# Residual stream by channel through two attention layers, one load of the image, and group means by 32x32 block turns and sums on VectorE

## The edit

The residual stream stays by channel in x0T through L0 and L1, updated in place. xin, x1, x2 by token, x1b and the loads of x by token go. The columns of ones go: the sums are taken before the division (`sum0_out` on VectorE for L0, the accumulator output of `exp1` for L1), the exponentials are divided on VectorE (`p0_scaled`, `p1_scaled`), and `p0t` and `p1t` wait for that. o0 and o1 give their output by channel. `x1t`, `gm1`, `gm2`, `x1b_out`, `bias_wide2` and the mean matrices go; `moments` and `normalised` read SBUF. The group mean is made by four VectorE instructions. x2t stays, turns x2b and writes the second half of the PSUM bank into whose first half `ont` writes; `onc` copies both. Biases are columns instead of rows repeated over partitions. All five orders are written anew; store(0) stands behind spread(6, 0).

```diff
-    (("mean1", P), ("w1_q", C), ... ("w1_o", C), ("bo_wide", C), ("gamma_wide", C)),
-    (("mean2", P), ("w2_q", C), ("w2_k", C), ("w2_v", C), ("b_out_wide", C), ("w2_o", C)),
+    (("w1_q", C), ... ("w1_o", C), ("gamma_wide", C)),
+    (("w2_q", C), ("w2_k", C), ("w2_v", C), ("w2_o", C)),
...
 def o0
-                mm(bank[b][:, 0:TILES * (C + 1)], p0T(i), gw_all[:, i % SLOTS].rearrange("p u c -> p (u c)"), ...
+                for u in range(TILES):
+                    last = mm(bank[b][:, u * P:(u + 1) * P], gw_all[:, i % SLOTS, u, :], p0T(i), start=True, stop=True)
...
 def o1
-                for u in range(TILES):
-                    for m in range(TILES):
-                        last = mm(bank[b][:, u * (C + 1):(u + 1) * (C + 1)], p1T(i)[:, m, u * P:(u + 1) * P],
-                                  v1_all[:, i % SLOTS, m, :], start=(m == 0), stop=(m == TILES - 1))
+                for m in range(TILES):
+                    last = mm(bank[b][:, 0:TOK], v1_all[:, i % SLOTS, m, :], p1T(i)[:, m, :],
+                              start=(m == 0), stop=(m == TILES - 1))
...
 def x2t
-                pe.wait_ge(s["x2"], i + 1)
+                pe.wait_ge(s["x2b"], i + 1)
+                    last = tr(bank[b][:, TOK + u * P:TOK + (u + 1) * P], x2b(i)[:, u * P:(u + 1) * P], ident)
...
+            def sum0_out(i, *marks):
+                dve.wait_ge(s["p0"], i + 1)
+                v.tensor_reduce(sum0(i), p0(i), AX.X, ALU.add).then_inc(s["sum0"], 1)
+            def p0_scaled(i, *marks):
+                dve.wait_ge(s["inv0"], i + 1)
+                v.tensor_tensor(p0(i), p0(i), inv0(i).unsqueeze(2).to_broadcast((P, TILES, POOLED)), ALU.mult)
 def x1_out
-                for u in range(TILES):
-                    last = v.scalar_tensor_tensor(out=x1(i)[:, u, :], in0=bank[home["o0", i]][...],
-                                                  scalar=inv0(i)[:, u:u + 1], in1=xin(i)[:, u, :], ...
+                v.tensor_tensor(x0T(i), bank[home["o0", i]][:, 0:TOK], x0T(i), ALU.add)
 def moments
-                v.bn_stats(bn[layer - 1](i), bank[home[f"x{layer}t", i]][:, 0:TOK])
+                v.bn_stats(bn[layer - 1](i), x0T(i))
+            def turned(i, layer, *marks):
+                dve.wait_ge(s[f"ms{layer}"], i + 1)
+                v.transpose(mvT[layer - 1](i), mv[layer - 1](i))
+            def group_sum(i, layer, *marks):
+                dve.wait_ge(s[f"mvT{layer}"], i + 1)
+                v.tensor_reduce(sumT[layer - 1](i), mvT[layer - 1](i).rearrange("p (k n) -> p k n", n=n), AX.X, ALU.add)
+            def group_scaled(i, layer, *marks):
+                dve.wait_ge(s[f"sumT{layer}"], i + 1)
+                v.tensor_scalar(gT[layer - 1](i), sumT[layer - 1](i), 1.0 / n, None, ALU.mult)
+            def turned_back(i, layer, *marks):
+                dve.wait_ge(s[f"gT{layer}"], i + 1)
+                v.transpose(gm[layer - 1](i), gT[layer - 1](i).unsqueeze(2).to_broadcast((P, 32 // n, n)))
 def normalised
-                v.tensor_scalar(xn[k](i), x[:, 0:TOK], x[:, TOK:TOK + 1], rstd[k](i), ALU.subtract, ALU.mult)
+                v.tensor_scalar(xn[k](i), x0T(i), gm[k](i)[:, 0:1], rstd[k](i), ALU.subtract, ALU.mult)
+            def p1_scaled(i, *marks):
+                dve.wait_ge(s["inv1"], i + 1)
+                v.tensor_tensor(p1(i), p1(i), inv1(i).unsqueeze(2).to_broadcast((P, TILES, TOK)), ALU.mult)
 def x2_out
-                for u in range(TILES):
-                    last = v.scalar_tensor_tensor(out=x2(i)[:, u, :], in0=bank[home["o1", i]][...], scalar=inv1(i)[:, u:u + 1],
-                                                  in1=x1b(i)[:, u, :], op0=ALU.mult, op1=ALU.add)
+                v.scalar_tensor_tensor(out=x0T(i), in0=bank[home["o1", i]][:, 0:TOK], scalar=bo1[:, :], in1=x0T(i),
+                                       op0=ALU.add, op1=ALU.add)
...
 def onc
-                copy(onT(i), bank[home["ont", i]][:, 0:TOK])
+                copy(onT(i), bank[home["x2t", i]][:, :])
 def exp1
-                              bias=nb1(i)[:, u:u + 1])
+                              bias=nb1(i)[:, u:u + 1], accum_out=sum1(i)[:, u:u + 1])
```

More of the change, by code:

```diff
@@ L1107, in x1_out @@
                 after(marks)
[L1108 to L1114 removed]
+                dve.wait_ge(s["o0"], i + 1)
@@ L1259, in _ @@
[L1259 to L1261 removed]
+            pool0(0); pool0(1); scale_w0(); nmax0_out(0); pool0(2); sum0_out(0); inv0_out(0); p0_scaled(0)
+            nmax0_out(1); pool0(3); sum0_out(1); nmax0_out(2); x1_out(0); inv0_out(1); moments(0, 1); p0_scaled(1)
@@ new lines, in _ @@
+            moments(2, 1); normalised(1, 1); mean(2, 1); inv1_out(0); p1_scaled(0); turned(2, 1); inv0_out(3)
+            mlp_folded(); group_sum(2, 1); nmax1_out(1); p0_scaled(3); group_scaled(2, 1); sum0_out(4)
+            turned_back(2, 1); variance(2, 1); inv0_out(4); variance_eps(2, 1); x2_out(0); p0_scaled(4); moments(0, 2)
+            normalised(2, 1); mean(0, 2); sum0_out(5); inv1_out(1); p1_scaled(1); x1_out(3); turned(0, 2)
+            moments(3, 1); group_sum(0, 2); mean(3, 1); group_scaled(0, 2); inv0_out(5); turned_back(0, 2)
@@ new lines, in _ @@
+            group_scaled(4, 1); variance_eps(1, 2); nmax1_out(3); turned_back(4, 1); nmax2_out(0, 1, 0)
+            variance(4, 1); normalised(1, 2); variance_eps(4, 1); x2_out(2); moments(2, 2); normalised(4, 1)
+            mean(2, 2); nmax2_out(0, 1, 1); turned(2, 2); inv1_out(3); group_sum(2, 2); p1_scaled(3)
+            group_scaled(2, 2); x1_out(5); turned_back(2, 2); variance(2, 2); variance_eps(2, 2); nmax1_out(4)
+            nmax0_out(7); normalised(2, 2); nmax2_out(1, 1, 0); sum0_out(6); moments(5, 1); nmax2_out(1, 1, 1)
@@ new lines, in _ @@
+            inv0_out(6); p0_scaled(6); mean(5, 1); x2_out(3); turned(5, 1); group_sum(5, 1); group_scaled(5, 1)
+            inv1_out(4); turned_back(5, 1); moments(3, 2); variance(5, 1); variance_eps(5, 1); p1_scaled(4)
+            mean(3, 2); x1_out(6); normalised(5, 1); moments(6, 1); turned(3, 2); nmax2_out(1, 0, 0); mean(6, 1)
+            group_sum(3, 2); nmax2_out(1, 0, 1); group_scaled(3, 2); turned(6, 1); sum0_out(7); turned_back(3, 2)
+            variance(3, 2); group_sum(6, 1); variance_eps(3, 2); nmax1_out(5); normalised(3, 2); nmax2_out(2, 1, 0)
@@ new lines, in _ @@
+            inv0_out(7); group_scaled(6, 1); nmax2_out(2, 1, 1); x2_out(4); turned_back(6, 1); variance(6, 1)
+            variance_eps(6, 1); inv1_out(5); p1_scaled(5); normalised(6, 1); moments(4, 2); p0_scaled(7); oinv_out(0)
+            on_out(0); mean(4, 2); x3_out(0); x1_out(7); turned(4, 2); moments(7, 1); group_sum(4, 2); nmax1_out(6)
+            mean(7, 1); turned(7, 1); group_sum(7, 1); group_scaled(4, 2); turned_back(4, 2); nmax2_out(2, 0, 0)
+            group_scaled(7, 1); turned_back(7, 1); variance(7, 1); variance(4, 2); variance_eps(4, 2)
```

443 lines of the change are left out of this document (196 added, 247 removed).

## The program it belongs to

```
L0: theta, phi, g = projections of x to 16, 16, 64 channels; phi and g max-pooled 2x2 (64 of 256 tokens stay)
    x1 = x + 0.7 * (softmax(theta phi^T) g) w_o + b          # softmax over 64 pooled tokens
L1: xn = groupnorm(x1, 32 groups of 4 channels)              # mean and variance over 256 tokens x 4 channels
    x2 = x1 + softmax(q k^T / sqrt(128)) v w_o + b_o         # one head, 256 x 256
L2: xn = groupnorm(x2, 16 groups of 8 channels)
    x3 = x2 + attention(xn, 8 heads of 16) w_out + b_out
L3: out = x3 + Hartley transform, two small layers by blocks with ReLU and soft threshold, transform back
```

## The kernel as it stood

| | |
|---|---|
| runs of the kernel before | 162.05, 162.05, 164.85 us, median 162.05 |
| the profiled execution | 161.73 us, its span 159.9 us |
| instructions | 3806 |
| busy: PE, PEld, DVE | 152.9, 117.0, 102.3 us |
| busy: ACT, POOL | 106.7, 53.1 us |
| granted TensorE clock | 1.00 in every stretch |
| DMA | 5.50 MB, 4.08 MB read from HBM |

### One profiled run, no edit

One profiled execution on the slowest core, in us unless ns is written; L12 is line 12 of the kernel. 1 busy time (PEld: TensorE's weight loads), 2 busy tenths in 40 slices (PEclk: granted clock), 3 DMA queues, 4 the chain that ended last, 5 costly groups with the idle time before them and its releaser, 6 DMA issues.

```text
span 159.9 us, 3806 instructions
## 1 busy us (share of the span) xinstructions
PE 152.9 (96%) x1437; PEld 117.0 (73%) x1437; DVE 102.3 (64%) x257; ACT 106.7 (67%) x245; POOL 53.1 (33%) x128
## 2 busy tenths in 40 slices
PE   7999999998999999999999999999999999999992
PEld 4787978877877767977576867567577675668992
DVE  0448778888978677658986656747685571225543
ACT  3669668757287656877357776675856778776970
POOL 6566886624802632643001125022004000024300
PEclk9999999999999999999999999999999999999999
DMA  5996000000000000000000000000002001000003
GB/s 151 239 365 264 6 2 0 2 4 0 0 0 8 0 0 4 4 0 4 0 4 6 4 0 4 3 7 0 0 3 75 0 4 37 0 4 0 21 16 131
DMA packets 3233, 5.50 MB, mean 34 GB/s; under 512 B 400, under 2 KB 2320, under 8 KB 3216
## 3 DMA queue, kind: packets, MB, share of 16 engines
q1 hardware_dynamic: 2928, 5.05, 9.5%
q10 hardware_dynamic: 288, 0.21, 0.4%
HBM read 4.08 MB, written 1.05 MB: 32 GB/s over the span
## 4 chain that ended last, share of the span: by engine, by line
PE 85%; DMA 4%; ACT 3%; DVE 2%; POOL 2%; issue 1%; SPq 1%; DVEq 0%
PE psum L692 11%; PE psum L703 10%; PE psum L671 9%; PE psum L619 5%; PE psum L599 5%; DMA tab<-in_weights 4%; PE psum L744 3%; PE psum L730 3%; PE psum L773 3%; PE psum L647 3%; PE psum L581 2%; PE psum L714 2%; PE psum L655 2%; PE psum L590 2%; PE psum L765 2%; PE psum L766 2%
## 5 line engine op out<-in xcount | busy, mean ns | idle before, releaser
L1181 DVE TENSOR_REDUCE nmax<-psum 128x4 f32<-128x1024 f32 x32 | 38.1, 1218 | 12.2 <-PE psum L671 12.1
L954 ACT ACTIVATE pT<-psum 128x1024 f32<-128x1024 f32 x32 | 31.7, 1022 | 9.1 <-PE psum L692 9.0
L692 PE MATMUL psum<-qk 32*128 32x256 f32 (+1 forms) x256 | 18.3, 400 | 0.3 <-ACT vaug_all L941 0.3
L671 PE MATMUL psum<-qk 16*128 16x256 f32 (+1 forms) x256 | 18.1, 397 | 0.3 <-ACT vaug_all L941 0.3
L703 PE MATMUL psum<-pT,vaug_all 128*32 128x256 f32 x256 | 17.1, 385 | 0.0
L365 POOL COPY zE<-zE 128x17 f32<-128x17 f32 x8 | 1.6, 199 | 40.6 <-ACT zE L970 40.6
L671 PEld LDWEIGHTS psum<-qk 16*128 16x128 f32 (+1 forms) x256 | 11.7, 184 | 4.5 <-issue 1.2
L692 PEld LDWEIGHTS psum<-qk 32*128 32x128 f32 (+1 forms) x256 | 11.6, 184 | 4.0 <-DVE nmax L1181 1.1
L429 POOL TENSOR_SCALAR nb<-nmax,e 128x1 f32<-128x1 f32 x16 | 5.8, 373 | 25.7 <-DVE nmax L1156 24.9
L359 POOL TENSOR_TENSOR rstd<-vare,half 128x1 f32<-128x1 f32 x16 | 8.8, 558 | 8.2 <-DVE vare L1139 8.1
L703 PEld LDWEIGHTS psum<-pT,vaug_all 128*32 128x32 f32 x256 | 6.7, 109 | 6.3 <-issue 2.0
(11 more groups left out here) (163 smaller groups left out, 352.7 us busy)
## 6 DMA issues: line engine op xcount, KB each, us to landing
out<-x SPq DMA_DIRECT2D x8, 128.0 KB, 2.0
tab<-in_weights SPq DMA_DIRECT2D x1, 708.0 KB, 9.5
tab<-in_weights SPq DMA_DIRECT2D x1, 640.0 KB, 5.7
x0T<-in_xT SPq DMA_DIRECT2D x4, 128.0 KB, 3.1
xin<-in_x SPq DMA_DIRECT2D x2, 256.0 KB, 7.4
x0T<-in_xT_rest SPq DMA_DIRECT2D x1, 512.0 KB, 7.7
xin<-in_x SPq DMA_DIRECT2D x1, 512.0 KB, 8.7
tab<-in_weights SPq DMA_DIRECT2D x1, 384.0 KB, 8.4
```

What stands on the lines that cost most here:

```text
L671: last = mm(bank[(b0, b1)[j // 2] + j % 2][:, u * TOK:(u + 1) * TOK], at[:, u, 0, :], at[:, :, 1, :], start=True, stop=True)
L692: last = mm(bank[(b0, b1)[j // 2] + j % 2][:, m * TOK:(m + 1) * TOK], at[:, m, 1, :], at[:, :, 0, :], start=True, stop=True)
L954: go(pT[g](i)[:, 2 * k:2 * k + 2].rearrange("p j m t -> p j (m t)"), pair(home["st", g, i][k]), ACT.Exp).then_inc(s["exp" + "EO"[g]], 1)
L1181: v.tensor_reduce(nmax2(i)[:, g, 2 * k:2 * k + 2, :], pair(home["sm", g, i][k]).rearrange("p j (u m) -> p j u m", u=TILES), AX.X, ALU.max, ...
```

## Forecast, written ahead of the run

TensorE and VectorE were taken as both nearly full before `ont`(0), TensorE alone behind. VectorE's 54.1 us at share 0.91 put `ont`(0) at 64.1; plus 94.5 behind and 1.8 around the span gave 160.4 us, range 155.3 to 167.

## Timing with the edit

New time over old: 0.9874, so faster.

The changed kernel takes 159.68 us (median; 159.53 to 161.2) against 162.05 for the kernel before on the same chip: ratio 0.9874, 95% interval 0.9829 to 0.9919. The forecast was 160.4 us and "within 2%", and that is where it lies. The parts of the sum behind it came out less well than the total.

What follows compares the result with a forecast made beforehand.

Steps and rivals of the forecast that it cites:

- within 2%: Whole kernel: the forecast case, 160.4 us, 1.0% faster than the median before; own range 158.8 to 163.5 us, chance 0.40.
- The sum of VectorE's work: VectorE ahead of `ont`(0): 47.6 us, less 6.4 removed or shortened, plus 12.95 added, gives 54.1 us.
- The share: VectorE's busy share of the stretch from 4.6 us to `ont`(0), taken at 0.91.
- TensorE's busy time: TensorE over the whole run: 5.5 us less, with net 7.0 us less ahead of `ont`(0); sign: under 150 us.
- `ont`(0): End of the front stretch: its start forecast at 64.1 us instead of 66.9; sign: between 60 and 68 us.
- what follows grows by 1.5: from 93.0 to 94.5 us: Stretch behind `ont`(0): TensorE work moved there lengthens it by 1.5 us, with equal stalls assumed.
- VectorE keeps up: Faster rival, front stretch: the new order fills VectorE to 0.97, `ont`(0) at 60.4, time 156.7 us; chance 0.36.
- Its new work is dearer: Slower rival, front stretch: VectorE becomes the bound with 60.0 us of work, time 166.8 us; chance 0.24.
- the rival's 2.4 us: Part of the slower rival: 14 divisions on VectorE each cost L1080's excess of 0.17 us more.
- The transfers matter: Rival, front stretch: if token loads had delayed it, about 1 us more gain, inside the range; no separate chance.
- Two machines: Premise: before `ont`(0) TensorE and VectorE are both nearly full; behind it TensorE alone counts.
- Small instructions: Each mean's four new VectorE instructions: 0.165 us each, 0.085 after overlap, 44 ahead of `on_out`(0), 3.7 us.

Runs made afterwards that it cites:

- transposes in front: Changed kernel plus 23 pairs of identity transposes on TensorE, all ahead of `ont`(0); 163.12 us, ratio 1.0057 to the kernel before.
- second profile: The changed kernel run and profiled once more with no edit; 159.54 us, ratio 0.9869 to the kernel before.
- transposes behind: Changed kernel plus the same 23 pairs of transposes on TensorE, nearly all behind `ont`(0); 164.14 us, ratio 1.0108 to the kernel before.
- memsets: Changed kernel plus an unused 256-column memset behind each of 16 norms on VectorE; 162.24 us, ratio 0.9993 to the kernel before.

## Review

### Why the prediction held, point by point

*The sum of VectorE's work held, in part by luck.* It was put at 54.1 us ahead of `ont`(0) and is 54.2. But what is added came to 14.9 us where I had 12.95, and so what goes or is shortened to 8.3 (14.9 + 47.6 - 54.2) where I had 6.4. The four small instructions of a mean took 5.4 us instead of 3.7, since a turn is 0.205 and not 0.165, and `variance` saved 0.3 instead of 1.35, at 0.268 instead of 0.16: its price came from a row whose scalar is a constant. On the other side I had not counted that one `x2_out` of six leaves the front altogether (0.6), and that the reciprocals of the sums read SBUF and overlap more (0.7). Two misses of 2 us cancelled.

*The share.* It was put at 0.91 and is 54.2 / (65.0 - 4.6) = 0.90. No row gave it; I had picked it above 0.87. Over the kernels run here the same share goes from 0.86 (transposes in front: 54.6 / (67.8 - 4.6)) to 0.93 (squares on VectorE: 56.85 / (65.5 - 4.6)), so it is a result of both engines' lists and not a property of the stretch.

*TensorE's busy time* is 146.7 us in the second profile, 6.2 less, where I had 5.5. Its place was wrong: 5.5 less in front where I had 7.0, and 0.7 less behind (88.15 against 88.87) where I had 1.5 more.

*`ont`(0)*: 65.0 measured, 64.1 forecast. It came later by 0.9 us, and 1.1 of it is the wait behind `x2b_out`: with that gone it is 63.9. I had written that GpSimd loses work and is idle most of the time, and had looked at its busy share, not at the order of its list. The kernel before has the same additions one at a time between other work; the new order puts three in a row ahead of a square that VectorE waits for; the change part should have followed them, as it did TensorE's.

*The step that failed: "what follows grows by 1.5: from 93.0 to 94.5 us".* It is 92.7. I had counted the work moved behind `ont`(0) and kept everything else there as before. Summing, from each matmul's start to the next one's, over the back stretch of both traces: the operations that moved (`o0`, `o1`, `qk1`, `s1`, `p1t`, `x2t`, `gm`, `sm`, `st`) take 2.0 us more, near the 1.5 of the forecast; all the others, whose number is the same in both, take 2.1 less. So the moved work came, and as much went elsewhere. It was not waits that went: TensorE's idle time behind `ont`(0) is 4.1 us before (93.0 - 88.87) and 4.5 after (92.7 - 88.15). What the two traces show is a price between steps that I hadn't counted. The matmuls of `pv` (weights of 128 x 32 in the trace) and of `sm` and `st` (16, 17 or 32 x 128) run on parts of TensorE's array side by side; I call the other steps full. One `pv` of 16 instructions is followed by another kind of step after 1.00 us; two `pv` side by side by the next step after 1.87. Kernel before, then after (start us, us):

```profile
75.45 1.07 PE L703 MATMUL psum<-pT,vaug_all 128*32 128x256 f32 x16
76.45 1.15 PE L671 MATMUL psum<-qk 16*128 16x256 f32 x16
```

```profile
70.73 1.94 PE L647 MATMUL psum<-pT,vaug_all 128*32 128x256 f32 x32
72.60 1.13 PE L570 MATMUL psum<-p1T,v_all 128*128 128x256 f32 x4
```

From start to start, the last matmul of `pv`, `sm` or `st` takes 0.30 to 0.31 us ahead of a step of another kind and mostly 0.20 ahead of one of its own, and a 128-column matmul of a full step takes 0.20 instead of 0.11 where one of these three comes next. Counted in TensorE's order behind `ont`(0), with `pv` as one kind, `sm` and `st` as the second and all others as the third, there are 63 changes of kind before (26 of them into `pv`, `sm` or `st` from a full step) and 47 after (19). At 0.09 us for each of the 7 changes less into such a step and 0.11 for each of the 9 less out of one, my estimate is 1.6 us, most of the 1.8 by which the stretch fell short of 94.5. All kernels with the new order have 92.5 to 93.2 us there, except the one with transposes behind; the kernel before without `gm` has 92.7 (159.0 - 66.3) in the old order, with three `gm` less and none of the moved work. Since the orders were written anew together with the change, this gain would belong to the new order and not to the move of the residual. It is read from the traces; no run changed only the order, so it isn't shown by an experiment. The two misses, +0.9 and -1.8, have opposite signs, and it is by that luck that the total is nearer than its parts.

*Rivals.* "VectorE keeps up" wanted 0.97 over the whole front. It holds for ten microseconds, 30 to 40 us with 9.71 of 10 (the line stands in the last section), where the kernel before had reached 0.87 at most. Over the whole it stays at 0.90. The kernel with `x2b_out` moved is 2.1% under the kernel before, at 158.79 us, still nearer the forecast than to that rival's 156.7. "Its new work is dearer" did not come: the divisions are at 0.281 and 0.689 and the chains of the means overlap. The page that I cited for it, the Trainium skill's "GPSIMD Engine Reference" (Specifications), has the two engines contend for their way into SBUF when VectorE has two SBUF inputs; beside the divisions the loser is GpSimd. Without the divisions its work up to `ont`(0) is 30.04 us instead of 32.14, for the same 75 instructions. By its lines, with divisions (second profile of the kernel after) and without:

```profile
L330 POOL TENSOR_TENSOR rstd<-vare,half 128x1 f32<-128x1 f32 x16 | 9.7, 606 | 25.1 <-DVE vare L1115 25.1
...
L359 POOL TENSOR_SCALAR w2n<-tab 128x128 f32<-128x128 f32 x3 | 1.7, 552 | 0.0
```

```profile
L330 POOL TENSOR_TENSOR rstd<-vare,half 128x1 f32<-128x1 f32 x16 | 9.0, 560 | 24.4 <-DVE vare L1115 24.4
...
L359 POOL TENSOR_SCALAR w2n<-tab 128x128 f32<-128x128 f32 x3 | 1.1, 372 | 0.0
```

The means hide how: of the 16 `rstd` with divisions 14 took 0.55 to 0.57 us, and two took 0.94, both started 0.16 us into a `p1_scaled`. VectorE's divisions kept their price, 0.68 us alone and 0.68 to 0.71 beside GpSimd, so the rival's 2.4 us were never there. But the row on which it rested was no stray: the same instruction as L1080 (L1022 in the kernel after) takes 0.291 us with GpSimd idle, against 0.461 beside GpSimd's additions. VectorE can be the loser too; here it wasn't. "The transfers matter" fell with the run without token loads.

*The premise.* "Two machines" was right, and the model of the front was too sharp: I had made it VectorE's work divided by a share. Measured, a microsecond of VectorE's work there is worth 0.35 (no means), 0.6 (no divisions, squares) or 0.8 us (memsets), and TensorE's work, 4.4 us behind, is worth 2.8 in front. Each price is that of its edit as a whole, with what it did to the chains and to GpSimd. Neither engine alone sets it. That each waits for the other by turns, through lists that are run in order, is the account that fits all of these runs; none singles it out. These are prices about the changed kernel and don't add up along the way to it: 5.5 us less on TensorE at 0.64 are 3.5 us, 6.6 us more on VectorE at 0.35 to 0.8 are 2.3 to 5.3, and `ont`(0) came 1.9 us earlier, more than even the low price allows.

*Small instructions.* By the rule that I had cited from the Trainium skill's "VectorE: DVE Perf Modes" (TRN2 errata) an instruction of 32 columns takes 0.094 us and the forecast would have been 156.9. The trace has 0.163 to 0.206, so going by the row was right. I had left out that the same section calls this rule too low for single operations and gives about 150 cycles as the measured fixed part. An estimate from that, at the 0.96 GHz given there, is 0.19 us for 32 columns and 0.16 for one, and the trace is near it (0.163 to 0.206, and 0.156 for L1115).

### What to carry to other kernels

When work moves from a full engine to one three quarters full, price it by neither engine's total: load and relieve each engine in that stretch, and read what a microsecond is worth (here 0.35 to 0.8 on VectorE, about 0.6 on TensorE in front, 1 behind). Follow every instruction that the change puts into an idle engine's list by its place, not by its share: three additions on GpSimd, 32% busy, cost 1.1 us of a span from which the change had taken 2.2. And when the orders are written anew together with a change, a stretch in which the work hardly changes can still get shorter: count the steps' neighbours, here the changes between full matmuls and those on parts of the array, and not only the steps.

### What the runs showed of the hardware

TensorE's clock can dip in the middle of a busy stretch. In the first profile of the kernel after, 30 to 40 us has a granted clock of 0.83; in the second, 1.00. The stretches, first and second profile:

```profile
30.00:40.00 10.00, 8.53 (x57) 6.31 (x56) 8.68 (x31) 5.27 (x16) 4.19 (x9) 0.83 0.00 1
```

```profile
30.00:40.00 10.00, 8.47 (x65) 6.47 (x66) 9.71 (x34) 6.14 (x19) 3.99 (x9) 1.00 0.01 2
```

What TensorE did before, in the same two timelines:

```profile
32.49 1.15 PE L615 MATMUL psum<-qk 16*128 16x256 f32 x16 [0.64 <-ACT qk L868]
34.30 0.98 PE L532 MATMUL psum<-xn,w1qk 128*128 128x256 f32 x2 [0.67 <-DVE xn L1123]
```

```profile
31.98 1.15 PE L615 MATMUL psum<-qk 16*128 16x256 f32 x16 [0.64 <-ACT qk L868]
33.79 0.67 PE L532 MATMUL psum<-xn,w1qk 128*128 128x256 f32 x2 [0.66 <-DVE xn L1123]
```

Both have the same two waits of 0.64 and 0.66 us; in one of them the next two matmuls of 256 columns take 0.98 us instead of 0.67, at the lower of the two levels (1.2 GHz), in the other they don't. The dip costs the span 1.7 us (159.4 against 157.7), most of what the change gains, and of the six timed executions of the second run one, with a mean clock of 0.989, has a span of 159.2 too. In the profile of the kernel before TensorE has no wait over 0.45 us between its first projections and `ont`(0). The run without token loads has a dip too, 0.83 from 10 to 20 us, behind waits of 0.62 and 0.63 us:

```profile
10.00:20.00 10.00, 9.60 (x51) 8.10 (x52) 6.04 (x25) 5.70 (x20) 5.92 (x15) 0.83 0.08 34
```

I had not expected waits this short to put the clock at risk. That they are its cause is a guess, not shown. For it: of the timed executions, 5 of 10 with the memsets and 3 of 6 with the squares on VectorE have a mean clock of 0.989, and these two kernels wait 0.88 and 0.70 us in the same place. Against it: the kernel with `x2b_out` moved has the same two waits of 0.64 and 0.67 us and no such execution among six, and the kernel before, whose profile has no such waits, has a mean clock of 0.979 to 0.989 in 10 of 62 executions. The other surprise is the price of a pointer: on VectorE, one column in SBUF costs 0.145 to 0.156 us where the scalars are constants (L1026, L1115), 0.206 where one is read from a tensor (L1023) and 0.268 where both are (L1109).
